# Sparse attention: the mask of the last three key tiles as a minimum over the weights

## The diff under test

For the key tiles 1 to 3 the mask product is gone from `columns`. Tile 0 keeps it. The transposed mask of tiles 1 to 3 is now written by ScalarE as `Relu(3.2e8 * m + 3e38)`, which is 3e38 where the key is seen and 0 where it isn't. After the exponential VectorE takes the minimum of the weights and this mask in place (`hide_masked`), one instruction for the four heads of a tile: 4 x 384, 4 x 256 and 4 x 128 elements a partition. The product with the values waits for it. The minimum of tile kt - 1 stands in VectorE's order ahead of the maxima of tile kt; that of tile 3 ahead of those of the next step's tile 0.

```diff
@@ -658,13 +658,12 @@
                 u = exp_slot(x.n, kt, j)
                 bank = col_slot(u) if j % per_bank(kt) == 0 else col_bank(u)
                 o = j % per_bank(kt) * W
+                first = sparse and kt == 0
                 mm = nc.tensor.matmul(s.ps[:, bank, o:o + W], ks[x.g][:, j * T + kt * P:j * T + (kt + 1) * P],
-                                      qs[x.g][:, j * T + q0:(j + 1) * T], start=True, stop=not sparse)
-                if sparse:
-                    mm = nc.tensor.matmul(s.ps[:, bank, o:o + W], c.identb[:, :],
-                                          maskt[x.bp][:, kt * T + q0:(kt + 1) * T], start=False, stop=kt > 0)
-                    if kt == 0:
-                        mm = nc.tensor.matmul(s.ps[:, bank, 0:P], c.fold[:, :], c.lnm[:, 0:P], start=False, stop=True)
+                                      qs[x.g][:, j * T + q0:(j + 1) * T], start=True, stop=not first)
+                if first:
+                    nc.tensor.matmul(s.ps[:, bank, o:o + W], c.identb[:, :], maskt[x.bp][:, 0:T], start=False, stop=False)
+                    mm = nc.tensor.matmul(s.ps[:, bank, 0:P], c.fold[:, :], c.lnm[:, 0:P], start=False, stop=True)
                 if (j + 1) % per_bank(kt) == 0:
                     mm.then_inc(s["st"], 1)
 
@@ -677,6 +676,8 @@
                         pe.wait_ge(s["of"], x.n)
                 if causal:
                     pe.wait_ge(s["msk"], 2 * (TPB * x.n + kt + 1))
+                if sparse and kt:
+                    pe.wait_ge(s["msk"], (TPB - 1) * x.n + kt)
                 pe.wait_ge(s["ex"], exp_slot(x.n, kt, GH - 1) + 1)
                 for j in range(GH):
                     mm = nc.tensor.matmul(s.ps[32 * j:32 * j + 32, 7, q0:T],
@@ -1084,6 +1085,13 @@
             if sparse:
                 key_row(1)
             dve.wait_ge(s["zero"], 1)
+            def hide_masked(x, kt):
+
+                dve.wait_ge(s["ex"], max(exp_slot(x.n, kt, GH - 1), col["mask", x.b, kt]) + 1)
+                block = copy_rows(pt[kt % 2], T)[:, :, kt * P:T]
+                top = maskt[x.bp][:, None, kt * T + kt * P:(kt + 1) * T].to_broadcast([P, GH, T - kt * P])
+                nc.vector.tensor_tensor(block, block, top, ALU.min).then_inc(s["msk"], 1)
+
             def maxima_ahead(n, kt, part):
                 x, t = step((TPB * n + kt + LEAD) // TPB), (kt + LEAD) % TPB
                 if x is None or part and heads_per_bank(max_width(t)) > 1:
@@ -1102,6 +1110,10 @@
             for n in range(CORE_STEPS):
                 before, x_ = step(n - 1), Step(n)
                 for kt in range(TPB):
+                    if sparse and kt > 1:
+                        hide_masked(x_, kt - 1)
+                    if sparse and kt == 0 and before is not None:
+                        hide_masked(before, TPB - 1)
                     maxima_ahead(n, kt, 0)
                     amid_tile(x_, kt)
                     maxima_ahead(n, kt, 1)
@@ -1109,6 +1121,8 @@
                     if kt == 2 and before is not None:
                         back_to_tokens(before)
                     between_tiles(x_, kt)
+            if sparse:
+                hide_masked(Step(CORE_STEPS - 1), TPB - 1)
             back_to_tokens(Step(CORE_STEPS - 1))
             for i in range(2):
                 output(B - 1, i)
@@ -1155,9 +1169,13 @@
                 nc.scalar.copy(mid[u % 4], rest[u % 4]).then_inc(s["mid"], 1)
 
             def mask_copy(b, kt):
+
                 bank = wait_slot(col["mask", b, kt])
-                nc.scalar.copy(maskt[b % 2][:, kt * T + kt * P:(kt + 1) * T], s.ps[:, bank, kt * P:T]
-                               ).then_inc(s["ex"], 1)
+                to, of = maskt[b % 2][:, kt * T + kt * P:(kt + 1) * T], s.ps[:, bank, kt * P:T]
+                if kt == 0:
+                    nc.scalar.copy(to, of).then_inc(s["ex"], 1)
+                else:
+                    nc.scalar.activation(to, of, ACT.Relu, bias=s["large"][:, 0:1], scale=3.2e8).then_inc(s["ex"], 1)
 
             def att_copy(b, i):
                 bank = wait_slot(col["att", b, i])
...
```

More of the change, by code:

```diff
@@ L402, in attention @@
     twice = pre == "affine"
-    sems = ["var", "sd", "sd2", "v2", "dve", "pre", "hb", "hsd", "hm", "hall", "wq", "wb", "xn", "hi", "mid", "lo", "wr0", "wr1", "wr2", "wr3", "ld0", "ld1", "ld2", "ld3",
+    sems = ["big", "var", "sd", "sd2", "v2", "dve", "pre", "hb", "hsd", "hm", "hall", "wq", "wb", "xn", "hi", "mid", "lo", "wr0", "wr1", "wr2", "wr3", "ld0", "ld1", "ld2", "ld3",
             "zero", "sel", "pool", "ks", "st", "ex", "sc", "mx", "nmd", "rp", "vs", "ov", "of", "msk", "g"]
@@ L418, in attention @@
         bufs += [("maskb", 2 * TPB * T, BF16), ("maskt", 2 * TPB * T, BF16), ("ksr", T, F32), ("kcol", TPB, F32),
-                 ("junk", P, F32), ("eq", T, F32), ("gb", TPB * T, BF16)]
+                 ("junk", P, F32), ("large", 1, F32), ("eq", T, F32), ("gb", TPB * T, BF16)]
     with stage(k, name, sems, bufs) as s:
@@ L1208, in _ @@
             if sparse:
+                act.wait_ge(s["big"], 1)
                 for kt in range(TPB):
@@ L1256, in _ @@
             nc.gpsimd.memset(s["mtb"][:, :], 0.0).then_inc(s["zero"], 1)
+            if sparse:
+                nc.gpsimd.memset(s["large"][:, :], 3e38).then_inc(s["big"], 1)
             ch.link(nc.gpsimd.memset(s["selb"][:, :], 0.0))
```

## The computation

```python
def _L0_attn_ref(x, Wq, bq, Wk, bk, Wv, bv, Wo, bo, Wks, bks):
    ...
    key_scores = x @ Wks + bks
    pos = jnp.arange(T)
    causal = pos[None, :] <= pos[:, None]
    masked = jnp.where(causal[None], key_scores[:, None, :], -jnp.inf)
    _, top_k_idx = jax.lax.top_k(masked, k_val)          # k_val = 64
    top_k_idx = jnp.minimum(top_k_idx, pos[None, :, None])
    ...
    logits = jnp.einsum('bhtd,bhtkd->bhtk', q, sparse_k) * scale
    probs = jax.nn.softmax(logits, axis=-1)
    out = jnp.einsum('bhtk,bhtkd->bhtd', probs, sparse_v)
    out = out.transpose(0, 2, 1, 3).reshape(B, T, C)
    return out @ Wo.T + bo
```

## Baseline

| | before |
|---|---|
| median of three runs | 2093.29 us |
| profiled execution, its own time | 2091.45 us |
| span of the profiled execution | 2089.7 us |
| PE (TensorE) busy | 1795.7 us (86%) |
| DVE (VectorE) busy | 1428.5 us (68%) |
| ACT (ScalarE) busy | 853.1 us (41%) |
| POOL (GpSimd) busy | 260.4 us (12%) |
| granted TensorE clock, mean | 0.939 of full speed |

### One profiled run, no edit

How to read it: one execution, slowest core, us unless ns; L and a number is a source line. 1 busy time by engine, 2 the same in 40 slices (tenths; PEclk the granted TensorE clock), 3 DMA queues, 4 the chain that set the end, 5 groups by cost and what they waited for, 6 DMA issues and landing times. The chain is left out here.

```text
span 2089.7 us, 24204 instructions
## 1 busy us (share of the span) xinstructions
PE 1795.7 (86%) x8391; PEld 996.8 (48%) x8452; DVE 1428.5 (68%) x2783; ACT 853.1 (41%) x1456; POOL 260.4 (12%) x341
## 2 busy tenths in 40 slices
PE   7779989797188999969999989979968899899797
PEld 6534545443163333334445556647744455444365
DVE  5377787545867777758886548569967666479624
ACT  1245445456815666641211012522226555533332
POOL 3002012100000111120110000000002435200200
PEclk9889999899598999988999999999988999999999
DMA  6143131000004212300000010000014223000000
GB/s 215 45 94 71 51 77 47 1 1 0 11 21 121 77 48 78 123 16 0 0 1 1 0 46 0 1 21 1 0 36 117 86 78 101 1 1 0 1 11 31
DMA packets 88860, 85.00 MB, mean 41 GB/s; under 512 B 13717, under 2 KB 83875, under 8 KB 88484
## 3 DMA queue, kind: packets, MB, share of 16 engines
q1 hardware_dynamic: 88740, 83.46, 14.2%
HBM read 62.44 MB, written 20.97 MB: 40 GB/s over the span
## 5 line engine op out<-in xcount | busy, mean ns | idle before, releaser
L1233 ACT ACTIVATE a_pt<-a_ps 128x512 f32<-128x512 f32 (+1 forms) x608 | 327.2, 579 | 269.9 <-PE a_ps L661 133.9
L966 DVE TENSOR_REDUCE a_nmf<-a_ps 128x2 f32<-128x1024 f32 (+2 forms) x224 | 253.7, 1145 | 83.0 <-PE a_ps L644 41.5
L644 PE MATMUL a_ps<-a_ks_,a_qs 96*128 96x512 bf16 (+3 forms) x768 | 254.2, 343 | 45.8 <-DVE a_nmf L966 12.7
L661 PE MATMUL a_ps<-a_qs,a_ks_ 128*128 128x512 bf16 (+3 forms) x711 | 228.6, 328 | 3.5 <-POOL a_qs L1283 1.9
L2116 PE MATMUL m_r_ps<-m_wq,m_r_xfb 128*128 128x512 f32 x384 | 175.2, 603 | 1.4 <-DVE m_r_prod L2456 1.4
L682 PE MATMUL a_ps<-a_pt,a_vsb 128*32 128x512 f32 (+3 forms) x1536 | 163.6, 498 | 7.3 <-POOL a_pt L1290 4.3
L661 PEld LDWEIGHTS a_ps<-a_qs,a_ks_ 128*128 128x128 bf16 x768 | 75.1, 98 | 178.8 <-ACT a_pt L1233 83.8
L1283 POOL COPY a_qs<-a_mrow 32x2048 bf16<-32x2048 bf16 x48 | 91.6, 1908 | 536.8 <-ACT a_mrow L1171 536.6
L956 DVE CUSTOM_DVE_ANT_0 a_ps<-a_ps,a_maskb 128x128 f32<-128x128 f32 (+3 forms) x256 | 118.8, 520 | 38.0 <-PE a_ps L644 29.0
L644 PEld LDWEIGHTS a_ps<-a_ks_,a_qs 96*128 96x128 bf16 x768 | 74.7, 99 | 120.6 <-DVE a_nmf L966 43.2
L549 PE MATMUL a_ps<-a_xfb,a_wqk 128*128 128x512 f32 x192 | 100.4, 661 | 15.3 <-DVE a_wks L1047 5.7
(11 more groups left out here) (483 smaller groups left out, 3436.8 us busy)
## 6 DMA issues: line engine op xcount, KB each, us to landing
a_qs<-a_scratch SPq DMA_DIRECT2D x288, 64.0 KB, 2.8
a_ks_<-a_scratch SPq DMA_DIRECT2D x288, 64.0 KB, 2.9
a_scratch<-a_hib SPq DMA_DIRECT2D x48, 128.0 KB, 1.8
a_scratch<-a_midb SPq DMA_DIRECT2D x48, 128.0 KB, 1.8
a_scratch<-a_lob SPq DMA_DIRECT2D x48, 128.0 KB, 1.7
tok_x1b<-in_xT SPq DMA_DIRECT2D x2, 2048.0 KB, 9.8
m_wq<-in_m_wqkv SPq DMA_DIRECT2D x1, 3072.0 KB
tok_x0b<-in_xT SPq DMA_DIRECT2D x4, 512.0 KB, 7.0
```

The costliest lines, as they stand in the source:

```text
L644: mm = nc.tensor.matmul(s.ps[:, bank, o:o + W], qs[x.g][0:R, j * T + t * P:j * T + (t + 1) * P], ks[x.g][0:R, j * T:j * T + W], start=True ...
L661: mm = nc.tensor.matmul(s.ps[:, bank, o:o + W], ks[x.g][:, j * T + kt * P:j * T + (kt + 1) * P], qs[x.g][:, j * T + q0:(j + 1) * T], start ...
L966: nc.vector.tensor_reduce(nm[x.par][:, first:first + n_], scores, AX.X, ALU.max).then_inc(s["mx"], 1)
L1233: nc.scalar.activation(to, copy_rows(s.ps[:, bank, 0:heads * (T - q0)], T - q0), ACT.Exp).then_inc(s["ex"], 1)
```

## Forecast, written ahead of the run

The prediction took VectorE to become the bound of the first attention: 247 us of work plus 24 us of waits, 271 us against 258, so 13 us more, and 2 us for the clock, giving 2108 us, range 2085 to 2130.

## Timing with the edit

New time over old: 1.0491, so slower.

The kernel took 2194.53 us, the median of four runs (2193.73 to 2197.38), against 2093.01 us before (also four runs, 2089.16 to 2094.00): a ratio of 1.0491, 95% interval 1.0473 to 1.0509, 101.5 us slower. The prediction had the direction right and the size far too small (15 us).

The account below looks back on a forecast made before the run.

Parts of the forecast that it names:

- What the removed products were worth: First attention: twelve mask products a step leave TensorE, which sets the pace, 1.36 us a step, 22 us over 16 steps.
- VectorE's added work: First attention: three minima a step add 3.7 us to VectorE, 59 us in all, perhaps 55 where neighbours overlap.
- VectorE becomes the bound: First attention, about 142 to 400 us: VectorE then needs 247 us and TensorE 214, so VectorE sets the length, unevenly.
- The sum: First attention: VectorE's 247 us of work plus 24 us of waits make 271 us against 258, 13 us more.
- The waits that no overlap hides: First attention: value products wait for the minimum, which stands ahead of maxima freeing TensorE's banks; 1.5 us a step, 24 us.
- The clock: First attention: lower clock after TensorE's longer gaps adds 2 us.

## Afterwards

### Why the prediction was right on the direction and wrong on the size

- **The main cause.** The value products of a key tile now wait for VectorE's minimum, and the change put that minimum behind all that VectorE does between two tiles. TensorE's own later row products, which VectorE needs for its next maxima, stand behind the waiting products. So the engines run in turn: in the sparse attention TensorE waited 86 us for minima (before: none) and VectorE 62 us for row products (before: 37). The stretch of 15 of the 16 attention steps, 248.3 us before, took 344.5 us. With the minimum moved ahead of VectorE's work between the tiles, and nothing else changed, the kernel took 2130.6 us in place of 2194.5; with only the value products put behind the tile's last row product, 2165.9; with both moves, 2114.0. So 80.5 of the 101.5 us hung on the order alone. VectorE's busy time in the stretch was nearly the same in all four, 243 to 247 us.
- **What the removed products were worth: wrong.** The prediction took 22 us off TensorE as the engine that sets the pace. With the mask products left out and nothing in their place the kernel gained 5.1 us (ratio 0.9972, 0.9959 to 0.9986) and TensorE's busy time in the stretch fell by 15.6 us. TensorE was 91% busy there before, but it also waited for VectorE's maxima, and 8.2 of the 15.6 us came back as idle time (30.5 us in place of 22.3).
- **VectorE's added work: nearly right.** 55 us were forecast for 16 steps, from the maxima's 1.02 ns an element and 0.19 us fixed; the stretch of 15 steps shows 57.3 us. The 1,536-element minimum was forecast at 1.76 us and took 1.75. The 1,024-element one was forecast at 1.24 us and took 1.69 in the mean, for a reason that the last section shows. The Trainium skill, "VectorE: DVE Perf Modes", section "The TRN2 errata", gives an fp32 tensor_tensor add as (N + 151) / 0.96 ns, which makes an estimate of 1.757 us for the minimum over 1,536 elements; the trace agrees.
- **"VectorE becomes the bound": wrong for the kernel as changed.** The sum put VectorE at 247 us of work in 271 us, for a window of 258 us before. In the stretch it did have 247 us of work, but in 344.5 us. Only the kernel with both moves comes near the picture (243.7 of 271.4 us), and it grew by 23.1 us from its 248.3, where the sum had 13; that both lengths read 271 us is chance, as the two windows differ. Adding up busy times told the length only as long as the engines could run ahead of each other, and the change took that away. The added work did bear out the direction: with the same minima on a buffer that nobody waits for, the kernel was already slower than the kernel before, 2124.0 us against 2090.7 beside it.
- **The waits that no overlap hides: the step that failed.** The prediction named both halves, the value product that waits and the minimum ahead of the maxima that free TensorE's banks, and added 1.5 us a step for them to VectorE's work, 24 us. In the stretch VectorE stood idle 97.8 us beside its work, 6.5 us a step, and TensorE 96.8 us. 1.5 us is about the length of one minimum (0.7 to 1.75 us). What the term left out is VectorE's order ahead of the minimum: biases, comparisons and statistics stand there, and in the timeline of the kernel after TensorE sat idle 4.48 us ahead of the value products at 251.6 us and 3.37 us ahead of those at 262.0 us. With the minimum cut to 8 elements and the wait kept, the kernel still lost 39.9 us against the one with neither, though the minima then took 17 us in all.
- **The work alone** cost 38.4 us: 2124.0 us with the minima on a buffer that nobody waits for, 2085.6 us with neither minima nor waits. Work and wait together cost 30.7 us more than the two alone. That the minimum's own length lies in the wait fits this, but no run shows it by itself.
- **The clock: mis-sized.** 2 us were allowed. In the stretch the granted clock fell from 0.98 to 0.83 of full speed, a mix of the two levels 2.4 and 1.2 GHz, and the products kept TensorE busy 247.7 us, against 210.4 in the kernel with neither minima nor waits, 37 us more. The clock follows TensorE's idle time in the stretch, roughly: 0.98 with 22 and 31 us, 0.92 to 0.94 with 51 to 61, 0.86 with 81, 0.83 with 97. The Trainium skill, "TensorE: Matmul & The Clock Gate", section "HAM oscillation", has idle gaps throw the array back to half clock; these clocks agree in their rough order. How much of the 37 us is part of the 101.5 was not isolated by a run, since the edits that took idle time away also raised the clock.

### What to carry to other kernels

When a step of a chain moves to another engine, don't add its duration to that engine's busy time only: find its place in that engine's order, add what stands ahead of it, and look at what stands behind the new wait on the waiting engine. If that is what the first engine needs next, the two will run in turn, however idle both are. So try the new link as early in its engine's order as its input allows, and its consumer later; here those two moves, with no work saved, were worth 80.5 of 101.5 us.

### What the runs showed of the hardware

VectorE's minimum from SBUF and GpSimd's copies in SBUF held each other up. At 207 us of the kernel after:

```profile
206.52 1.89 POOL L1304 COPY a_qs<-a_mrow 32x2048 bf16<-32x2048 bf16 x1 [16.78 <-ACT a_mrow L1189]
...
207.02 2.47 DVE L1093 TENSOR_TENSOR a_pt<-a_pt,a_maskt 128x1024 f32<-128x1024 f32 x1
208.47 1.27 POOL L1296 COPY a_vsb<-a_v 128x256 f32<-128x256 f32 x1
```

A minimum of the same size took 1.22 us at 260.73, and a copy like the second takes 0.40 us when nothing is beside it. This minimum ends 1.08 us after the first copy does, a little less than its own length, and the second copy ends 0.25 us after the minimum. With the minima cut to 8 elements (0.16 us in the median) the same meeting shows only the delay: the minimum ends with the copy, at 194.25 us.

```profile
192.35 1.89 POOL L1304 COPY a_qs<-a_mrow 32x2048 bf16<-32x2048 bf16 x1 [12.62 <-ACT a_mrow L1189]
...
192.84 1.41 DVE L1093 TENSOR_TENSOR a_pt<-a_pt,a_maskt 128x8 f32<-128x8 f32 x1
```

And where the minimum starts first, it keeps its 1.22 us and the copy takes 2.53 us in place of 1.89 (from the kernel with both moves):

```profile
212.02 1.22 DVE L1093 TENSOR_TENSOR a_pt<-a_pt,a_maskt 128x1024 f32<-128x1024 f32 x1
...
212.46 2.53 POOL L1300 COPY a_qs<-a_mrow 32x2048 bf16<-32x2048 bf16 x1 [4.84 <-ACT a_mrow L1185]
```

So they ran one after another rather than side by side. The mean of the 1,024-element minima of the kernel after was 1.69 us in place of 1.22, so this cost VectorE some 7.5 us in 16 steps (0.47 us each). The Trainium skill, "SBUF — State Buffer", section "SBUF: two separate sides", calls the port pair that VectorE and GpSimd share an exclusive lock, also for a VectorE operation with two SBUF inputs against a GpSimd operation that reads SBUF; these rows agree.
